# Pair products of 24 fields: multiplying each pair in two halves, with five split slots and three load slots of W

## The edit

VectorE multiplies columns 0 to 1023 and 1024 to 2047 of a pair in two instructions, each behind its own wait for the matmuls of those columns. `piece_done` counts halves. TensorE waits for the first half of the piece two pairs before ahead of block 0 and for the second half ahead of block 2. The store still waits for both halves. The last pair, which was multiplied by blocks, stays so. W has three load slots in place of four, and five split slots in place of three.

```diff
+HALF = 1024
-W_SLOTS = 4
-SPLIT_SLOTS = 3
+W_SLOTS = 3
+SPLIT_SLOTS = 5
...
-    NB = B // BLOCK
+    NB, HALVES = B // BLOCK, B // HALF
+    PER_HALF = NB // HALVES
...
-                    sp.wait_ge(piece_done, q + 1)
+                    sp.wait_ge(piece_done, HALVES * (q + 1))
...
-                if q >= 2:
-                    pe.wait_ge(piece_done, q - 1)
                 for b in range(NB):
                     g = NB * r + b
+                    if q >= 2 and b % PER_HALF == 0:
+
+                        pe.wait_ge(piece_done, HALVES * (q - 2) + b // PER_HALF + 1)
...
-                    act.wait_ge(piece_done, plan.load_freed[f, nth])
+                    act.wait_ge(piece_done, HALVES * plan.load_freed[f, nth])
...
-                    dve.wait_ge(piece_done, plan.piece_after[q])
+                    dve.wait_ge(piece_done, HALVES * plan.piece_after[q])
                 if q < PAIRS - 1:
-                    dve.wait_ge(prod_ready, NB * (q + 1))
-                    nc.vector.tensor_tensor(page[k][:], prod_ps[q % 2][:], src[:], ALU.mult).then_inc(piece_done, 1)
+                    for h in range(HALVES):
+                        half = slice(h * HALF, (h + 1) * HALF)
+                        dve.wait_ge(prod_ready, NB * q + PER_HALF * (h + 1))
+                        nc.vector.tensor_tensor(page[k][:, half], prod_ps[q % 2][:, half], src[:, half],
+                                                ALU.mult).then_inc(piece_done, 1)
```

More of the change, by code:

```diff
@@ L170, in _ @@
                     for b in range(NB):
-                        sp.wait_ge(piece_done, q + 1 + b)
+                        sp.wait_ge(piece_done, HALVES * q + 1 + b)
                         sp.dma_start(out[q, :, cols(b)], page[k][:, cols(b)]).then_inc(tail_sent[b], 16)
```

## The program it belongs to

```python
# x: (2048, 24, 128) float32, W: (276, 128, 128) float32
pairs = np.array(list(itertools.combinations(range(24), 2)))
pi, pj = (pairs[:, 0], pairs[:, 1])
p = jnp.einsum('bpe,pef->bpf', x[:, pi, :], W) * x[:, pj, :]     # (2048, 276, 128)
```

## Baseline

| | before |
|---|---|
| median of 3 runs | 832.81 us (831.1 to 833.57) |
| profiled execution: time / span | 836.76 / 834.8 us |
| TensorE matmul busy | 787.0 us, 94%, 3312 matmuls |
| VectorE busy | 653.4 us, 78% |
| ScalarE busy | 143.8 us, 17% |
| GpSimd busy | 231.7 us, 28% |
| DMA | 336.40 MB, 403 GB/s over the span |
| chain that ended last | PE 76%, DMA 15%, DVE 7% |

### One profiled run, no edit

One profiled execution on the slowest core, in us unless ns is written; L12 is line 12 of the kernel. 1 busy time (PEld: TensorE's weight loads), 2 busy tenths in 40 slices (PEclk: granted clock), 3 DMA queues, 4 the chain that ended last, 5 costly groups with the idle time before them and its releaser, 6 DMA issues.

```text
span 834.8 us, 8982 instructions
## 1 busy us (share of the span) xinstructions
PE 787.0 (94%) x3312; PEld 613.9 (74%) x3312; DVE 653.4 (78%) x304; ACT 143.8 (17%) x377; POOL 231.7 (28%) x355
## 2 busy tenths in 40 slices
PE   4999999999999999898998989989989989989896
PEld 3777777777777777676776767767767767767674
DVE  1898888888888887786878868868858868868687
ACT  3332222122122121111212102111102111121012
POOL 5553333233132231121313113113113122121114
PEclk8999999999999999999999999999989999999998
DMA  8999999999999999999999999999989999999999
GB/s 337 380 419 421 424 423 424 421 419 424 418 424 421 423 420 424 420 423 417 426 394 410 412 386 390 397 369 387 398 352 382 389 392 396 389 364 384 427 426 365
DMA packets 54474, 336.40 MB, mean 403 GB/s; under 512 B 6048, under 2 KB 6048, under 8 KB 15904
## 3 DMA queue, kind: packets, MB, share of 16 engines
q1 hardware_dynamic: 41904, 295.72, 86.3%
q10 hardware_dynamic: 12528, 40.11, 12.6%
HBM read 46.40 MB, written 289.41 MB: 402 GB/s over the span
## 4 chain that ended last, share of the span: by engine, by line
PE 76%; DMA 15%; DVE 7%; issue 1%; SPq 0%; POOL 0%; ACT 0%; DVEq 0%; ACTq 0%
PE prod_ps L229 26%; PE prod_ps L231 25%; PE prod_ps L230 25%; DMA out_dram<-page 13%; DVE page L322 7%; DMA page<-x_dram 1%; DVE page L326 0%; DVE x_lo L300 0%; SPq L155 0%; POOL x_lo L194 0%; ACT x_hi L269 0%; DVEq L109 0%; POOL w_lo L186 0%; SPq L149 0%; SPq L145 0%
## 5 line engine op out<-in xcount | busy, mean ns | idle before, releaser
L322 DVE TENSOR_TENSOR page<-prod_ps,page 128x2048 f32<-128x2048 f32 x275 | 629.8, 2290 | 161.5 <-PE prod_ps L231 120.0
L229 PE MATMUL prod_ps<-x_hi,w_hi 128*128 128x512 f32 x1104 | 446.7, 405 | 40.1 <-DVE page L322 24.5
L230 PE MATMUL prod_ps<-x_lo,w_hi 128*128 128x512 f32 x1104 | 435.7, 395 | 0.0
L231 PE MATMUL prod_ps<-x_hi,w_lo 128*128 128x512 f32 x1104 | 435.5, 394 | 0.0
L229 PEld LDWEIGHTS prod_ps<-x_hi,w_hi 128*128 128x128 f32 x1104 | 209.4, 190 | 130.2 <-issue 60.5
L186 POOL TENSOR_TENSOR w_lo<-w_sb,w_hi 128x128 fp32r<-128x128 f32 x276 | 127.0, 460 | 567.0 <-ACT w_hi L256 564.4
L231 PEld LDWEIGHTS prod_ps<-x_hi,w_lo 128*128 128x128 f32 x1104 | 209.9, 190 | 47.1
L230 PEld LDWEIGHTS prod_ps<-x_lo,w_hi 128*128 128x128 f32 x1104 | 210.5, 191 | 35.5
L256 ACT CAST w_hi<-w_sb 128x128 fp32r<-128x128 f32 x276 | 82.6, 299 | 654.8 <-PE prod_ps L231 653.0
L194 POOL TENSOR_TENSOR x_lo<-page,x_hi 128x512 fp32r<-128x512 f32 x75 | 105.6, 1409 | 27.0 <-ACT x_hi L269 24.3
L269 ACT CAST x_hi<-page 128x512 fp32r<-128x512 f32 x100 | 61.8, 621 | 25.0 <-PE prod_ps L231 12.3
## 6 DMA issues: line engine op xcount, KB each, us to landing
out_dram<-page SPq DMA_DIRECT2D x275, 1024.0 KB, 10.9
page<-x_dram ACTq DMA_DIRECT2D x22, 1024.0 KB, 10.1
w_sb<-w_dram ACTq DMA_DIRECT2D x65, 256.0 KB, 7.8
page<-x_dram SPq DMA_DIRECT2D x4, 1024.0 KB, 11.0
page<-x_dram SPq DMA_DIRECT2D x4, 256.0 KB, 4.1
w_sb<-w_dram SPq DMA_DIRECT2D x4, 256.0 KB, 14.1
out_dram<-page SPq DMA_DIRECT2D x4, 256.0 KB, 4.6
```

What stands on the lines that cost most here:

```text
L229: nc.tensor.matmul(prods[:, cols(b)], hi[:], x_hi[g % X_SLOTS][:], start=True, stop=False)
L230: nc.tensor.matmul(prods[:, cols(b)], hi[:], x_lo[g % X_SLOTS][:], start=False, stop=False)
L231: nc.tensor.matmul(prods[:, cols(b)], lo[:], x_hi[g % X_SLOTS][:], start=False, stop=True).then_inc(prod_ready, 1)
L322: nc.vector.tensor_tensor(page[k][:], prod_ps[q % 2][:], src[:], ALU.mult).then_inc(piece_done, 1)
```

## Measured

The kernel now needs 0.58% less time.

The changed kernel takes 828.94 us (median of 8 runs, 827.93 to 829.76) against 834.03 us for the kernel before, timed beside it (8 runs). The ratio is 0.9942, with a 95% interval of 0.9921 to 0.9962: faster by 0.6%, 5.1 us.

What follows compares the result with a forecast made beforehand. The prediction took TensorE to set the pace over the first 300 us and stores later. It summed 832.8 - 22 + 11 + 2 to about 824 us, with 813 to 834 in 8 of 10 cases.

Steps and rivals of the forecast that it cites:

- 9 us of gain for the halves: Whole kernel: 22 us saved from shorter stalls and half clock, 11 us returning as other waits, 2 us for extra waits.
- nothing for the slots: W's slots: deeper splits cover ScalarE's delays, three load slots shorten W's lead; both put at zero.
- the change cannot help: First 300 us: TensorE sets the pace, busy 99.62 of 100 us from 100 to 200 us, so no gain.
- each stall behind a store ends 1.08 us sooner: From 300 to 800 us: TensorE restarts after the first half; 17 stalls, about 1.08 us each, at most 18 us.
- 4 us of half clock saved: After long stalls TensorE ran at half clock and the DMA then ran dry; shorter stalls save perhaps 4 us.
- half of it all given back: DMA share is 0.96 and TensorE meets full pages sooner, so half of the 22 us returns as other waits.
- 2 us for an extra wait: Every pair: the extra wait of each pair may cost 2 us in all.
- 1.21 us was forecast: VectorE's multiply of 1024 columns: about 1.21 us, estimated from 2290 ns for 2048 columns and 673 ns for 512.
- the slow case: Stores are the true limit, nothing gained; extra wait costs 0.03 us in each of 275 pairs: about 841 us; slower 0.13.

## Review

### Why the forecast of the change was too large

The forecast was 824 us, 8.8 us under the time before; the change gave 828.94 us, 5.1 us under. The direction was right, the size was not. The change has two parts, and the sum had them as 9 us of gain for the halves and nothing for the slots. The halves alone, with the slots of before, gain 10.7 us (823.48 against 834.13 us), and the slots take 5.5 us of it back.

**The slots were put at zero; this is the term that missed the size.** The reasoning was that deeper splits cover ScalarE's delays and that TensorE hardly waited for W in the stalls. It looked at the later stretch and not at the start. With five split slots ScalarE needs the second chunk of W before it may round the second row of x, and that chunk was queued behind the fields: ScalarE waits 9.95 us, the second row starts at 20.82 instead of 15.69 us, and from 0 to 30 us the DMA moves about 2.5 MB less (302 instead of 333 GB/s for 20 us, 176 instead of 361 for 10 us), which is some 5.9 us at its later rate of 421 GB/s. From 100 to 400 us the DMA moves 421 to 422 GB/s before and after the change, so nothing is caught up there. This is shown three ways. The slots alone made the kernel before 0.4% slower (837.74 us); without them the halves took 823.48 us, 5.5 us less than the full change; and with the second chunk issued ahead of the fields the full change took 823.84 us.

**The halves came out near the forecast, but not by the steps that it gave; that is partly luck.** The forecast said that in the first 300 us, where TensorE is 99.62% busy, the change cannot help, and that later each stall behind a store ends 1.08 us sooner, 18 us in all; with 4 us of half clock saved, half of it all given back and 2 us for an extra wait, that made 9 us. The place was right: up to 400 us TensorE does 1622 matmuls with the halves alone and did 1616 before, and the gain comes from 400 to 800 us, 1657 against 1583. The stalls were not: with the halves alone TensorE's stalls behind VectorE from 300 to 800 us fell by 6.5 us (24.5 to 18.0), and they stayed at 24.2 us in a kernel in which TensorE waits for both halves at once, and which is still 8.2 us faster than before.

What the forecast missed is that TensorE was not the limit where it looked busy. Before, TensorE and VectorE ran in a closed loop over two PSUM buffers. The timeline gives its length: a fill starts at 120.00 us, its last matmul ends at 123.00, the multiply runs from 123.10 to 125.39, and the buffer is filled again from 125.55. That is 5.55 us for two pairs, 2.78 us for one, just the pace of 431 matmuls in 100 us. TensorE by itself needs at most 2.71 us (443 in 100 us with the halves alone). So the loop, not TensorE, set the pace between the stalls. The forecast took 99.62% busy as proof that TensorE was the limit.

Opening the loop at either end is enough for most or all of the gain. With halves and TensorE waiting for both, the kernel took 825.89 us; with TensorE's waits by halves and VectorE waiting for the whole product, 821.95 us. With both waits as before and only two instructions in place of one, it took 836.73 us, the gaps between the pairs came back, and TensorE did 426 matmuls from 100 to 200 us. The main cause of the gain is therefore that half a multiply, 1.1 us, is taken out of the loop of PSUM buffers: 10.7 us without the slots. It isn't that the instructions are shorter.

**Where the faster pace pays.** From 100 to 400 us the DMA moves 421 to 423 GB/s with the loop closed and open, so an early lead of TensorE ends in waits: with the halves alone VectorE waits 19.2 us for stores from 20 to 300 us, where it waited 0.8. The first 300 us gain nothing, as forecast, but because the DMA is full there and not because TensorE is. From 400 to 800 us the DMA moved only 392 GB/s before, and moves 407 with the halves alone; there pieces that are done sooner bring the end nearer. This fits the size: 2.78 less 2.71, more exactly 0.075 us, in each of 276 pairs would be 20.7 us by this reckoning, and 10.7 came out. The 1583 matmuls of that stretch are only 132 pairs, for which 0.075 us each make about 10 us, an estimate and an upper one, as the pace counts only between stalls. That half of a gain comes back was thus foreseen; it is the half of the first 400 us.

How the 10.7 us divide between this pace, shorter stalls and the clock is not shown. Stretches at the lower of TensorE's two levels (granted clock 0.50, 1.2 GHz) stand in the trace of the kernel before behind long stalls, as from 616 to 618 us behind one of 3.2 us. The granted clock from 400 to 800 us was 0.98 before, 1.00 with the halves alone, and 0.99 with both waits of before put back, which did no better than before all the same. Over the timed runs its mean is 0.987 before and 0.992 with the halves alone; 0.005 of some 830 us is about 4 us, an estimate, and as much as the forecast had for it.

Three kernels with an open loop and a good start end at 821.95, 823.48 and 823.84 us. What limits them is open: they move 404 to 407 GB/s from 400 to 800 us, below the 421 to 423 of earlier, and no run took bytes away.

**The small terms.** The multiply of 1024 columns took 1217 ns, and 1.21 us was forecast. The extra wait of each pair, forecast at 2 us, and at 0.03 us a pair in the slow case, shows no cost: TensorE does 443 matmuls from 100 to 200 us with it.

### What to carry to other kernels

With two buffers between two engines, add up the loop, fill, hand over, drain, hand back, and compare it with twice the time of the slower engine before calling that engine the limit; a busy share of 99% with small gaps at the borders can be a closed loop. Then ask in which stretch a faster pace can reach the end: where the stores already fill the DMA, it only moves the wait. Splitting the drain opens the loop, and one of the two new waits may be enough. When a look-ahead is made deeper, follow the in-order engine through its first iterations: what it now asks for first must also be loaded first.

### What the runs showed of the hardware

The hand-overs by semaphore in the loop are short: 0.10 us from the end of the last matmul's record to VectorE (123.00 to 123.10 us), and 0.12 us from VectorE to TensorE's weight load (125.39 to 125.51 us).

The fp32 multiply from PSUM has a fixed part that the three widths show: 673, 1217 and 2290 ns for 512, 1024 and 2048 columns. The Trainium skill, "VectorE: DVE Perf Modes", section on the TRN2 errata, gives (N + 151) / 0.96 ns for an fp32 tensor_tensor add of N elements; an estimate by it is 1224 ns for 1024 columns, and the trace agrees within 1% at 1024 and 2048 columns, and is 3% shorter at 512.

The DMA held 420 to 423 GB/s in windows of 100 us from 100 to 400 us, stores with some loads. The Trainium skill, "DMA: Bandwidth & Descriptors", section "Where 436 GB/s comes from", says that for transfers between HBM and SBUF the HBM side binds at about 358 GB/s, half of a stack's rate for each of two cores, and that the fabric's ceiling is 435 GB/s, with 425 GB/s measured for a transfer of 16 MB. In this kernel, on one core, the trace lies above the first and near the other two, and the measurement decides.
